# Attention products in two column halves on one schedule, alternating row halves, and a reordered prologue

## What was changed

The products of one group are split into two blocks of 256 of the 512 query columns (`part` 0 and 1), placed at units by one table for all phases. The tiles have one table as well, and a tile's two matmuls come in an order that depends on the unit: behind a unit of row half 0 the tile begins with half 1, and the reverse. The turn of the sums moves to unit 8 in all phases, and ScalarE copies `bank_o` out after 7 units instead of 6. In the prologue the order of loads, of the cuts on GpSimd, of the norm on ScalarE and of the transposes and projections on TensorE changes, the staging of step 2 moves behind the first shift, and TensorE gets two matmuls of no use after each tile ahead of the first step from tile 9 on.

```diff
--- before.py
+++ after.py
@@ -54,11 +54,12 @@
 
 
 
-PV_AT = ({14: 0, 16: 1, 19: 2, 22: 3, 28: 4, 31: 5}, {14: 0, 17: 1, 20: 2, 23: 3, 26: 4, 29: 5},
-         {15: 0, 18: 1, 21: 2, 24: 3, 27: 4, 30: 5})
-PV_BEFORE = ({1: 6, 4: 7}, {2: 6, 5: 7}, {0: 6, 3: 7})
-SUMS_AT = (10, 8, 9)
-OUT_AFTER = 6
+TILES_AT = (1, 4, 6, 7, 10, 12, 14, 16, 17, 19, 21, 24, 25, 28, 29, 31)
+BEFORE_AT = {0: ((6, 0),), 2: ((6, 1),), 5: ((7, 0),), 6: ((7, 1),)}
+PRODUCTS_AT = {10: ((0, 0),), 12: ((0, 1),), 14: ((1, 0),), 16: ((1, 1),), 18: ((2, 0),), 20: ((2, 1), (3, 0)), 22: ((3, 1),),
+               24: ((4, 0),), 26: ((4, 1),), 28: ((5, 0),), 30: ((5, 1),)}
+SUMS_AT = 8
+OUT_AFTER = 7
 WS = 4
 
 
@@ -69,14 +70,6 @@
               9: (("products", 2),), 10: (("products", 3),), 13: (("products", 4),), 14: (("products", 5),)}
 SUMS_PAIR = 3
 ROUTE_PAIR = 10
-
-
-def tiles_by(phase, u):
-
-    bank = (phase * UNITS + u) % EB
-    if u == UNITS - 1:
-        return MAXU
-    return (tiles_by(phase, u - 1) if u else 0) if bank == 0 else (u + bank) // 2
 
 
 def block_program(nc: bass.Bass, x, wqkT, bqk, wvT, bv, woT, bo, router_w, router_b, w1, b1T, w2, b2,
@@ -495,9 +488,9 @@
             sp.dma_start(id_f[:, :], ident).then_inc(in_ident, 16)
             sp.dma_start(wqk_sb[:, :, :], wqkT.rearrange("j c o -> c j o")).then_inc(in_proj, 16)
             sp.dma_start(bqk_sb[:, :], bqk).then_inc(in_proj, 16)
+            sp.dma_start(x_sb[:, KT:2 * KT, :], x_t[:, KT:2 * KT, :]).then_inc(in_x[1], 16)
             sp.dma_start(cos_sb[:, :], cos).then_inc(in_rope, 16)
             sp.dma_start(sin_sb[:, :], sin).then_inc(in_rope, 16)
-            sp.dma_start(x_sb[:, KT:2 * KT, :], x_t[:, KT:2 * KT, :]).then_inc(in_x[1], 16)
             sp.dma_start(wv_sb[:, :], wvT).then_inc(in_v, 16)
             sp.dma_start(bv_sb[:, :], bv.partition_broadcast(P)).then_inc(in_v, 16)
             sp.wait_ge(ones_set, 1)
@@ -546,7 +539,6 @@
                 store_keys(sp, 0, others, part, slice(0, T), rows_out)
             sp.wait_ge(rows_out, 16 * 6)
             stage(sp, 1, 1)
-            stage(sp, 2, 2)
             sp.wait_ge(part_lo, 4)
             for part in range(3):
                 store_queries(sp, 1, slice(0, H * D), part, rows_out)
@@ -557,6 +549,7 @@
             sp.dma_start(b1_sb[:, :], b1T).then_inc(in_late, 16)
             sp.dma_start(b2_sb[:, :], b2).then_inc(in_late, 16)
             bring_shift(sp, 0, 0)
+            stage(sp, 2, 2)
             load_raw(sp, 0)
             sp.wait_ge(rows_out, 16 * 9)
             sp.wait_ge(rows_late, 16 * N_STORES)
@@ -650,9 +643,14 @@
                 pool.tensor_tensor(part[:, 2, n, :], rest[:, n % 2, w, :], part[:, 1, n, :],
                                    ALU.subtract).then_inc(part_lo, 1)
 
-            for k in range(2 * NBLK):
+
+            take_rest(0)
+            low_parts(0)
+            take_rest(1)
+            for k in range(2, 2 * NBLK):
                 take_rest(k)
-                low_parts(k)
+                low_parts(k - 1)
+            low_parts(2 * NBLK - 1)
             pool.wait_ge(zeroed, N_ZEROED)
             for p in range(NBUF):
                 pool.memset(Vs[p][:, :, :, D:D + 1], 1.0).then_inc(vones_ok, 1)
@@ -794,14 +792,14 @@
             modulate_h(0)
             modulate_h(1)
             first_parts(0)
-            normalise_late(range(KT, KT + 3))
+            normalise_late(range(KT, KT + BT))
             middle_parts(0)
             first_parts(1)
-            normalise_late(range(KT + 3, KT + 6))
+            normalise_late(range(KT + BT, KT + BT + 2))
+            modulate_h(2)
             middle_parts(1)
-            modulate_h(2)
             first_parts(2)
-            normalise_late(range(KT + 6, NT))
+            normalise_late(range(KT + BT + 2, NT))
             middle_parts(2)
             modulate_h(3)
             first_parts(3)
@@ -845,7 +843,7 @@
                         summed = True
                         act.wait_ge(pv_mm, n * KT)
                         act.copy(oT[:, :], bank_o[:, :]).then_inc(oT_ok, 1)
-                    if not evicted and u >= SUMS_AT[phase] + 2:
+                    if not evicted and u >= SUMS_AT + 1:
                         evicted = True
 
                         act.wait_ge(o_tr, n)
@@ -1288,18 +1286,19 @@
             project(0)
             project(1)
             transpose_x(2)
+            project(2)
             transpose_x(3)
-            project(2)
             project(3)
+            pe.wait_ge(mod_ok, 1)
             pe.wait_ge(silu_wide, B)
             for b in range(B):
                 mm = pe.matmul(bank_s[1][:, b * C:(b + 1) * C], silu_w[:, b, :], wmod_sb[:, 2, :], start=True, stop=True)
             mm.then_inc(mod_mm, 1)
-            def max_tile(m, q, r):
+            def max_tile(m, q, r, halves=(0, 1)):
 
                 hh, t = r // BT, r % BT
                 wait(pe, max_ok, m * MAXU + r - 1)
-                for half in range(2):
+                for half in halves:
                     rows = slice(half * HALF, half * HALF + ROWS)
                     mm = pe.matmul(bank_m[r % 2][:, half * TB:(half + 1) * TB], Qs[q][rows, hh, t * P:(t + 1) * P],
                                    Ks[q][rows, hh, :], start=True, stop=True)
@@ -1314,10 +1313,12 @@
                 pe.matmul(bank_e[:, bank * TB:(bank + 1) * TB], Ks[p][rows, hh, at * P:(at + 1) * P], Qs[p][rows, hh, :],
                           start=True, stop=True).then_inc(score_mm, 1)
 
-            def products(n, p, phase, g):
+            def products(n, p, phase, g, part=None):
+
 
 
                 at, half = g // 2, g % 2
+                cols = slice(0, TB) if part is None else slice(part * (TB // 2), (part + 1) * (TB // 2))
                 pe.wait_ge(exp_ok, n * UNITS + (at * 2 * HG + 2 * (HG - 1) + half + 1))
                 if g == 0:
                     pe.wait_ge(v_staged, n + 1)
@@ -1327,9 +1328,11 @@
                         pe.wait_ge(attn_ok, 1)
                 for hh in range(HG):
                     u = (at * HG + hh) * 2 + half
-                    mm = pe.matmul(bank_o[hh * VW:(hh + 1) * VW, :], Vs[p][:, half * (KT // 2) + at, hh, :],
-                                   prob[:, (phase * UNITS + u) % RING, :], start=(g == 0), stop=(g == KT - 1))
-                mm.then_inc(pv_mm, 1)
+                    mm = pe.matmul(bank_o[hh * VW:(hh + 1) * VW, cols], Vs[p][:, half * (KT // 2) + at, hh, :],
+                                   prob[:, (phase * UNITS + u) % RING, cols], start=(g == 0 and part != 1),
+                                   stop=(g == KT - 1 and part != 0))
+                if part != 0:
+                    mm.then_inc(pv_mm, 1)
 
             def turn_sums(n):
                 pe.wait_ge(oT_ok, n + 1)
@@ -1384,15 +1387,18 @@
                 pe.wait_ge(shift_in[p], (n // NBUF + 1) * 32)
                 for u in range(UNITS):
                     score(n, p, p, u)
-                    for j in range(tiles_by(p, u - 1) if u else 0, min(tiles_by(p, u), len(tiles))):
-                        if j == MAXU - SKEW:
-                            pe.wait_ge(staged[next_but_one], staged_count(n + 2))
-                        max_tile(*tiles[j])
-                    if u in PV_BEFORE[p] and not first:
-                        products(n - 1, (n - 1) % NBUF, (n - 1) % NBUF, PV_BEFORE[p][u])
-                    if u in PV_AT[p]:
-                        products(n, p, p, PV_AT[p][u])
-                    if u == SUMS_AT[p] and not first:
+                    for j in range(len(tiles)):
+                        if TILES_AT[j] == u:
+                            if j == MAXU - SKEW:
+                                pe.wait_ge(staged[next_but_one], staged_count(n + 2))
+
+                            max_tile(*tiles[j], (1 - u % 2, u % 2))
+                    if not first:
+                        for g, part in BEFORE_AT.get(u, ()):
+                            products(n - 1, (n - 1) % NBUF, (n - 1) % NBUF, g, part)
+                    for g, part in PRODUCTS_AT.get(u, ()):
+                        products(n, p, p, g, part)
+                    if u == SUMS_AT and not first:
                         turn_sums(n - 1)
                     for what, block in CHAIN_IN.get(u, ()) if ending else ():
                         if what == "turn":
@@ -1434,6 +1440,13 @@
                                 pe.wait_ge(exp_ok, n * UNITS)
                             turn_normalised(which)
 
+            def keep_busy(count, rows):
+
+
+
+                for i in range(count):
+                    pe.matmul(bank_s[0], rows[0:ROWS, 0, 0:P], rows[0:ROWS, 0, :], start=True, stop=True)
+
 
             pe.wait_ge(rope_half, 4 * NBLK)
             pe.wait_ge(staged[0], 48)
@@ -1446,9 +1459,12 @@
                     pe.wait_ge(hT_ok, NBLK)
                 if r in (2, 4, 6, 8):
                     project_v(r // 2 - 1)
+                elif r > 8:
+                    keep_busy(2, Qs[0])
             pe.wait_ge(staged[1], 64)
```

(1 more changed line is left out.)

## The computation

```python
h = _layernorm(x) * (1 + ca) + sa
q = rope((h @ Wq.T + bq).reshape(B, T, H, D))      # B=2, T=1024, H=16, D=8
k = rope((h @ Wk.T + bk).reshape(B, T, H, D))
v = (h @ Wv.T + bv).reshape(B, T, H, D)
scores = jnp.einsum('bthd,bshd->bhts', q, k) / np.sqrt(D)
attn = jax.nn.softmax(scores, axis=-1)
out = jnp.einsum('bhts,bshd->bthd', attn, v).reshape(B, T, C)
x = x + ga * (out @ Wo.T + bo)
...
x = x + gb * ffn(layernorm(x) * (1 + cb) + sb)     # 16 experts, top 4
```

## The kernel as it stood

| | |
|---|---|
| median of 3 runs | 605.28 us (602.98 to 611.61) |
| profiled execution: own time / span | 604.78 / 603.0 us |
| PE busy | 549.0 us (91%) |
| DVE busy | 524.4 us (87%) |
| ACT busy | 464.8 us (77%) |
| POOL busy | 154.9 us (26%) |
| mean granted TensorE clock | 0.955 of full |

### Its profile

The page is one execution under the profiler, slowest core; times in us unless marked ns, Lnnn a source line. Parts: engine busy times, 40 slices in busy tenths (PEclk is TensorE's granted clock), DMA queues, the critical chain, the costliest instruction groups (busy, mean ns, idle before and its releaser), DMA issues.

```text
span 603.0 us, 9568 instructions
## 1 busy us (share of the span) xinstructions
PE 549.0 (91%) x3099; PEld 253.7 (42%) x3099; DVE 524.4 (87%) x752; ACT 464.8 (77%) x829; POOL 154.9 (26%) x206
## 2 busy tenths in 40 slices
PE   4776899899999998999899989978899999999996
PEld 3342122222212222222221224446666888888884
DVE  7699979998989999999997995569784999999996
ACT  2631578888878888888886886767775899999995
POOL 2666104431446244224422433000000000000000
PEclk9887599999979999999997999999898999999999
DMA  6389041344134324432441352022154534445322
GB/s 199 80 197 311 20 101 51 64 107 104 56 56 107 82 38 96 107 85 42 88 108 55 54 177 107 1 89 82 52 96 143 184 130 154 146 132 168 95 88 70
DMA packets 52954, 62.12 MB, mean 103 GB/s; under 512 B 7277, under 2 KB 34685, under 8 KB 52905
## 3 DMA queue, kind: packets, MB, share of 16 engines
q1 hardware_dynamic: 50456, 58.37, 36.3%
q10 hardware_dynamic: 2448, 3.15, 1.4%
HBM read 45.46 MB, written 15.99 MB: 102 GB/s over the span
## 4 chain that ended last, share of the span: by engine, by line
PE 52%; DVE 31%; ACT 10%; issue 3%; DMA 2%; POOL 1%; SPq 0%; ACTq 0%; DVEq 0%; POOLq 0%
PE bank_o L1330 21%; DVE neg_max L1037 13%; PE bank_e L1314 11%; DVE g_sb L1213 11%; PE bank_m L1304 7%; ACT g_hi L919 5%; DVE g_lo L1221 5%; ACT prob L840 2%; PE bank_m L1273 2%; DMA cb<-comb_rows 2%; PE bank_m L1476 1%; PE bank_e L1489 1%; PE bank_e L1486 1%; PE bank_m L1478 1%; PE bank_m L1477 1%
## 5 line engine op out<-in xcount | busy, mean ns | idle before, releaser
L1037 DVE TENSOR_REDUCE neg_max<-bank_m 128x1 f32<-128x1024 f32 x256 | 296.3, 1215 | 27.6 <-PE bank_m L1304 25.7
L840 ACT ACTIVATE prob<-bank_e 128x512 f32<-128x512 f32 x480 | 252.9, 608 | 66.1 <-PE bank_e L1314 64.9
L1304 PE MATMUL bank_m<-Ks,Qs 48*128 48x512 bf16 x512 | 141.0, 409 | 19.1 <-DVE neg_max L1037 16.4
L1314 PE MATMUL bank_e<-Qs,Ks 50*128 50x512 bf16 x480 | 145.0, 396 | 6.8 <-ACT prob L840 5.3
L1330 PE MATMUL bank_o<-prob,Vs 128*32 128x512 f32 x1024 | 140.0, 620 | 1.3 <-ACT prob L840 1.3
L1314 PEld LDWEIGHTS bank_e<-Qs,Ks 50*128 50x128 bf16 x480 | 36.5, 95 | 160.0 <-ACT prob L840 140.1
L1213 DVE TENSOR_TENSOR g_sb<-g_sb,cb 128x512 f32<-128x512 f32 x128 | 83.2, 691 | 14.6 <-ACT g_sb L910 7.0
L919 ACT CAST g_hi<-g_sb 128x512 fp32r<-128x512 f32 x128 | 78.5, 623 | 20.6 <-DVE g_sb L1213 14.9
L910 ACT ACTIVATE g_sb<-bank_m,bias 128x512 f32<-128x512 f32 x128 | 85.8, 688 | 5.8 <-PE bank_m L1478 5.6
L1221 DVE TENSOR_TENSOR g_lo<-g_sb,g_hi 128x512 fp32r<-128x512 f32 x128 | 83.2, 691 | 5.8 <-ACT g_hi L919 0.7
L1476 PE MATMUL bank_m<-h_hi,w_hi 128*128 128x512 f32 x128 | 51.3, 401 | 0.9 <-DVE h_lo L1103 0.9
(11 more groups left out here) (167 smaller groups left out, 496.1 us busy)
## 6 DMA issues: line engine op xcount, KB each, us to landing
cb<-comb_rows SPq DMA_DIRECT2D x64, 256.0 KB, 3.2
Qs<-q_rows SPq DMA_DIRECT2D x32, 192.0 KB, 4.1
Ks<-k_rows SPq DMA_DIRECT2D x31, 192.0 KB, 5.1
raw_w<-in_w SPq DMA_DIRECT2D x32, 128.0 KB, 2.5
high_rows<-high_w SPq DMA_DIRECT2D x16, 256.0 KB, 2.0
low_rows<-low_w SPq DMA_DIRECT2D x16, 256.0 KB, 2.6
w_hi<-high_rows SPq DMA_DIRECT2D x16, 256.0 KB, 2.6
w_lo<-low_rows SPq DMA_DIRECT2D x16, 256.0 KB, 2.9
```

The lines of the kernel that those rows point to most:

```text
L840: act.activation(prob[:, at:at + wide, :], bank_e[:, bank * TB:(bank + wide) * TB].rearrange("p (a t) -> p a t", t=TB), ACT.Exp, scale=flo ...
L1037: dve.tensor_reduce(neg_max[q][:, r:r + 1], bank_m[r % 2][:, :], AX.X, ALU.max, negate=True).then_inc(max_ok, 1)
L1304: mm = pe.matmul(bank_m[r % 2][:, half * TB:(half + 1) * TB], Qs[q][rows, hh, t * P:(t + 1) * P], Ks[q][rows, hh, :], start=True, stop=True)
L1314: pe.matmul(bank_e[:, bank * TB:(bank + 1) * TB], Ks[p][rows, hh, at * P:(at + 1) * P], Qs[p][rows, hh, :], start=True, stop=True).then_in ...
```

## A guess before measuring

No engine alone was taken to fill the 20.0 us step; VectorE, with a floor of some 18.4 us, lost time at TensorE's product stops. 605.3 - 12.5 (steps) - 2 (prologue) - 3 (clock) = 587.8 us; predicted 588, range 577 to 601.

## On the chip

New time over old: 0.956, so faster.

The kernel after takes 580.25 us (median, 579.22 to 581.46) against 606.70 us of the kernel before beside it; the ratio is 0.956 with a 95% interval of 0.949 to 0.963. Beside the experiments the kernel before ran 25 and 13 times more, with medians of 603.53 and 603.97 us, so the gain is 23 to 26 us. The forecast was 588 us, in a range of 577 to 601.

What follows compares the result with a forecast made beforehand.

Steps and rivals of the forecast that it cites:

- the main step: Attention steps: product stops half as long let VectorE sit nearer its floor, about 19.1 us a step, 0.9 us less.
- the clock of the first step: First attention step, clock 0.71 before: the extra matmuls ahead of it hold the clock, about 3 us gained.
- the alternation of row halves: Attention steps, TensorE: each score and tile matmul follows one on the other row half, saving 1 to 2 us a step.
- The step time: Attention steps: from 20.0 to about 19.1 us, 0.9 us less, over 14 steps 12.5 us.
- The cost of splitting: Products on TensorE: sixteen blocks of some 0.57 us cost 9.1 us a step instead of 8.0, 1.1 us more.
- TensorE's time: Attention steps: with the split's cost set against the alternation's saving, TensorE comes out about even or a little lower.
- The prologue: Ahead of the attention steps: projection 2 starts ahead of the last transposes, where VectorE waited 4.32 us; about 2 us gained.

## Looking back

### Why the prediction was right, and which of its terms were not

The forecast was 588 us, 17 us faster than before, and the kernel took 580.25 us against 603.5 to 606.7 us. Direction and range held, and so did the main step, shorter stops of TensorE that keep the other engines supplied. The steps of attention gained more than forecast, the clock of the first step less, and the alternation of row halves, which was to pay for the split, did nothing.

**What caused the gain.** The stop of the score matmuls behind a group of products became shorter, 0.57 us instead of 0.99 us, in an order that spreads the stops evenly. It needs both. With whole products in the new order the kernel took 601.9 us; with halved products whose halves stand directly behind each other, so that the stop is 1.0 us again, 603.15 us; with whole products in the old order and the new prologue 601.3 us; with halved products in the old order 644.8 us; with both 580.25 us. In the even order the shorter stop is thus worth 21.7 us, nearly the whole gain.

**Why the length of the stop counts in the even order.** ScalarE can be at most three score banks ahead, 3 x 0.515 = 1.54 us of exponentials. From the release of a bank over the last score, the products and the next score's landing it took 1.87 us with a stop of 0.99 us, so ScalarE waited 0.33 us at most groups, and in steps of 20.28 us the trace shows exactly that wait. With 0.57 us the way takes some 1.45 us and the wait is gone; it remains, with 0.46 us, only where the new table has two blocks in one place. The step is then 18.78 us, with VectorE and TensorE each busy 59.3 of 60 us.

**What held the kernel before back.** Its step of 19.99 us was not this loop. Where its groups stood close, TensorE worked without a wait and took 3.72 us for six scores, three tiles and two groups, which is 3.4 us of work for VectorE; where they stood apart, TensorE waited for VectorE. So neither was full: from 100 to 160 us TensorE was busy 56.7 of 60 us and VectorE 55.9. From 200 to 260 us the chain that ended last had TensorE for 75% and the row maxima for 18%. In the kernel after, with the work level over the step, it had TensorE for 96% and the row maxima not at all. With halved products in the old order the same six scores and three tiles and four blocks take 4.22 us: the split alone makes the crowded part longer.

**The step time, right in mechanism, the gain too small.** The prediction had VectorE lose 0.3 to 1 us at the stops, above a floor of 18.4 us, and guessed 19.1 us a step; it came to 18.78 us. The floor stands up: sixteen maxima at 1.13 us and 0.3 us for the turn. What was guessed was how much of the loss would stay, 0.7 us, and 0.4 us did. No loop was worked out for it; the one over three banks, added up for the even order, would have shown ScalarE's waits vanish rather than shrink (25.5 us of them from 100 to 280 us before, 4.1 us after; VectorE's were 13.2 us, and none is listed after). 13 steps at 1.21 us gave 15.7 us, where 14 steps at 0.9 us were put at 12.5.

**The cost of splitting, right.** Sixteen blocks at 0.57 us were forecast, from 0.14 us of fill and drain in 0.99 us; single blocks measure 0.57 us, and a second one directly behind the first only 0.43 us. The page "TensorEngine Tiling (Array Packing)" of the Trainium skill says under Key Properties that changing the tiling mode drains TensorE. The trace agrees: products use 32 columns of all 128 rows, scores half of the rows, and the 0.14 us is there when the one follows the other and missing when two blocks of products meet.

**The alternation of row halves, wrong.** It was to save 1 to 2 us of TensorE a step. With the order of the halves put back the kernel took 580.19 us, no difference. With blocks at the even units most gaps hold a score of each half and a tile, and their four matmuls pair up in either order, in 0.53 to 0.54 us. That TensorE's time would come out about even or a little lower was therefore right for the wrong reason. By the timelines the even count helps a little: twelve such matmuls take 1.73 us as a gap of five and one of seven before (0.76 and 0.97 us), and 1.6 us as three gaps of four after. And TensorE had idle time to give: it was busy 56.7 of 60 us before, 59.3 us after.

**The prologue, not established.** 2 us were forecast from the 4.3 us that VectorE waited for the third projection. The first row maximum begins 2.6 us earlier. With the new prologue alone the median was 2.2 us lower, but that is no established difference (ratio 0.997, 0.994 to 1.001), and in that profile the first copy of the sums came only 0.8 us earlier than before.

**The clock of the first step, wrong.** Idle matmuls were to hold it, for 3 us. They kept TensorE busy for 10.0 of 10 us from 54 to 64 us, against 5.5 us before, and the granted clock was 0.50 (the 1.2 GHz level) in both kernels, and 0.50 and 0.51 from 64 to 74 us. From 74 to 78 us the kernel before was granted 0.61 and the one after 1.00, so full clock did come some 3 us sooner; but with the new prologue and its idle matmuls alone it was 0.60, so these are not the cause by themselves. As an estimate, 3 us less at half speed are worth 1.5 us at most, and they lie within the 2.3 us by which the first copy of the sums comes earlier.

**Two drops of the clock, not counted.** The profile of before had two stretches at half clock in the middle, which lengthened two steps by 2.2 and 2.6 us. No run here isolates them. They come at other places, or not at all, in other kernels with whole products, so they are no sure part of the gain. Of 25 more executions of the kernel before, the fastest, 600.46 us, had the highest mean clock, 0.968, and the slowest, 612.26 us, the lowest, 0.941. The kernel after, at 0.970 to 0.974, is still 20.2 us faster than that fastest one, so some 3 of the 23 us to the median are, as an estimate, the clock's.

### What to carry to other kernels

Where a tensor engine feeds another one through a few banks and does a second job in between, add up one round: release of a bank, the last matmul, the whole second job, the landing of the next result. Compare it with what the banks hold; if it is longer, cut the second job into blocks just short enough, even where the cuts cost the busy engine time, for here 1.1 us more of products a step bought 1.5 us. And place the blocks evenly, with an even number of half-row matmuls in each gap: where one part of a step is crowded for one engine and another part for a second, each waits for the other in turn. Here the same cut gained 21.7 us in an even order and cost over 40 us in an uneven one, of which some 26 us lie in the steps themselves and the rest where the clock was low for longer.

### What the runs showed of the hardware

- The clock stayed at half although TensorE was busy. In the kernel after it was granted 0.50 for about 20 us from the end of the prologue on, of which TensorE was busy 10.0 of 10 and then 9.73 of 10 us. The page "TensorE: Matmul & The Clock Gate" of the Trainium skill says under "What's actually happening" that activity releases the throttle; in these 20 us it did not, and the measurement decides. What released it at about 74 us stays open.
- Two half-row matmuls of 512 columns share about 0.22 us. Between two groups or blocks of products a gap of two takes 0.32 us, three take 0.53 us as four do, five take 0.76 us and seven 0.97 us.
- Splitting an f32 product of 512 columns into two of 256 directly behind each other cost nothing that shows: a stop of 1.00 to 1.01 us instead of 0.99 to 1.00 us.
